# Steering the last eight rows of three pair stores to other DMA engines

**Profiler page.** One profiled execution on the slowest core, in us unless ns is written; L12 is line 12 of the kernel. 1 busy time (PEld: TensorE's weight loads), 2 busy tenths in 40 slices (PEclk: granted clock), 3 DMA queues, 4 the chain that ended last, 5 costly groups with the idle time before them and its releaser, 6 DMA issues.

```text
span 147.5 us, 5826 instructions
## 1 busy us (share of the span) xinstructions
PE 124.9 (85%) x2584; PEld 115.3 (78%) x2584; DVE 74.3 (50%) x179; ACT 69.7 (47%) x152; POOL 8.2 (6%) x18
## 2 busy tenths in 40 slices
PE   0899594967587999999998999999998999999640
PEld 0898594956576899989997899999987999999540
DVE  4144634327163646656563663746556566563540
ACT  3153370633353715565647337375565265644420
POOL 3000000000000033000000060000000400000000
PEclk9999999999999999999999999999999999999998
DMA  5999999999999999999999999999999999999965
GB/s 143 398 436 440 417 424 417 432 431 357 427 424 427 409 430 418 424 426 436 424 416 431 420 420 424 414 436 420 435 420 427 420 416 389 417 410 420 431 265 199
DMA packets 6633, 59.63 MB, mean 404 GB/s; under 512 B 961, under 2 KB 1497, under 8 KB 2784
## 3 DMA queue, kind: packets, MB, share of 16 engines
q1 hardware_dynamic: 5712, 57.34, 93.4%
q0 software_dynamic: 912, 2.16, 3.9%
HBM read 28.31 MB, written 31.19 MB: 403 GB/s over the span
## 4 chain that ended last, share of the span: by engine, by line
PE 81%; issue 7%; ACT 3%; DVE 3%; DMA 2%; DVEq 0%
PE gram_ps L216 38%; PE tr_ps L192 35%; PE tr_ps L232 8%; DMA tile_x<-in_x_dram 2%; DVE pairs L316 2%; ACT gram L299 1%; ACT xT L270 1%; ACT gram L294 1%; DVE gram L282 0%; ACT gram L278 0%; DVEq L47 0%; DVEq L309 0%
## 5 line engine op out<-in xcount | busy, mean ns | idle before, releaser
L192 PE MATMUL tr_ps<-ident,tile_x 128*128 128x128 f32 x432 | 56.8, 285 | 9.1 <-issue 4.5
L216 PE MATMUL gram_ps<-xT 128*53 128x52 f32 x2048 | 57.9, 214 | 5.6 <-issue 5.5
L216 PEld LDWEIGHTS gram_ps<-xT 128*53 128x53 f32 x2048 | 53.5, 129 | 11.2 <-issue 10.8
L192 PEld LDWEIGHTS tr_ps<-ident,tile_x 128*128 128x128 f32 x432 | 49.3, 146 | 11.4 <-issue 9.9
L270 ACT COPY xT<-tr_ps 128x512 f32<-128x512 f32 x64 | 39.3, 640 | 38.6 <-PE tr_ps L192 38.0
L270 DVE COPY xT<-tr_ps 128x384 f32<-128x384 f32 x64 | 34.6, 558 | 37.5 <-PE tr_ps L192 35.0
L294 DVE COPY gram<-gram_ps 117x416 f32<-117x416 f32 x16 | 9.5, 592 | 22.3 <-PE gram_ps L216 22.3
L299 DVE COPY gram<-gram_ps 26x416 f32<-26x416 f32 x32 | 18.7, 584 | 0.8
L294 ACT COPY gram<-gram_ps 117x416 f32<-117x416 f32 x15 | 7.6, 505 | 22.0 <-PE gram_ps L216 22.0
L232 PE MATMUL tr_ps<-ident,gram 117*128 117x117 f32 x104 | 14.0, 285 | 2.5 <-DVE gram L282 1.3
L232 PEld LDWEIGHTS tr_ps<-ident,gram 117*128 117x128 f32 x104 | 12.6, 207 | 4.0 <-DVE pairs L316 1.5
(11 more groups left out here) (5 smaller groups left out, 0.6 us busy)
## 6 DMA issues: line engine op xcount, KB each, us to landing
out_dram<-tile_x SPq DMA_DIRECT2D x16, 1728.0 KB, 34.4
tile_x<-in_x_dram SPq DMA_DIRECT2D x14, 1728.0 KB, 18.4
out_dram<-pairs POOLq DMA_DIRECT2D x3, 658.1 KB, 12.3
tile_x<-in_x_dram SPq DMA_DIRECT2D x3, 448.0 KB, 4.2
tile_x<-in_x_dram SPq DMA_DIRECT2D x1, 896.0 KB, 7.5
tile_x<-in_x_dram SPq DMA_DIRECT2D x1, 832.0 KB, 9.0
out_dram<-pairs SPq DMA_DIRECT2D x1, 702.0 KB, 4.3
tile_x<-in_x_dram SPq DMA_DIRECT2D x1, 384.0 KB, 5.7
```

The source lines that it names most:

```text
L192: last = nc.tensor.transpose(tr_ps[fill % 2][:, half, f - f0, :], tile_x[slot][:, f, :], ident[:])
L216: last = nc.tensor.matmul(gram_ps[g][HALF_ROW * h:HALF_ROW * h + half_rows, q, 0:half_cols], two.rearrange("p b f -> p (b f)")[:, 1:HALF * ...
```

**Timings so far.**

| what | value |
| --- | --- |
| time, median of 3 runs (lowest to highest) | 149.36 us (149.2 to 149.73) |
| the profiled execution's time | 149.34 us |
| its span in the profile | 147.5 us |
| PE busy | 124.9 us (85%) |
| DVE busy, ACT busy | 74.3 us (50%), 69.7 us (47%) |
| SyncE's DMA queue: packets, MB, share of 16 engines | 5712, 57.34, 93.4% |
| GpSimd's DMA queue: packets, MB, share of 16 engines | 912, 2.16, 3.9% |
| last wait of GpSimd's stores before they are issued | the pair copies of DVE |

**Reference program.**

```python
# embeddings: (2048, 27, 128) float32
interactions = jnp.einsum('bfd,bgd->bfg', embeddings, embeddings)
flat_interactions = interactions[:, _TRIU_I, _TRIU_J]      # 351 pairs
flat_embeddings = embeddings.reshape(B, -1)                # 3456 floats
return jnp.concatenate([flat_embeddings, flat_interactions], axis=1)
```

**Change tried.** The full part of each pair store, its rows and its bytes stay. The steering transfers change: ahead of the first part it is 5 rows for the first supertile as before, and for the other two a single element; ahead of the second part it is 8 rows in place of 4. By the round-robin order that the program counts on, the first part starts at DMA engine 5 in all cases and leaves out engine 4, as before, and the eight last rows go to engines 12 to 15 and 0 to 3 instead of 8 to 15.

```diff
             most = P - P // 16
             for s in range(supers - 1):
-                steer(2 * s, FIRST_ENGINE)
+                if s == 0:
+                    steer(0, FIRST_ENGINE)
+                else:
+
+                    pool.dma_start(steer_to[0:1, 2 * s, 0:1, 0:1], x[0:1, 0:1, 0:1]).then_inc(steered, 16)
                 for u in (units - 2, units - 1):
                     wait_fill_copied(pool, turn_fill(s, u))
                 store_pairs(s, 0, most)
-                steer(2 * s + 1, 9 - FIRST_ENGINE)
+                steer(2 * s + 1, 8)
                 store_pairs(s, most, P)
```

**Forecast.** TensorE's nearly gapless chain and then the last pair store, landing 4.3 us after issue, were taken to set the end. Adding 0 to 0.24 us either way at tile 9 and about 0 at the end gave 149.3 us, range 148.8 to 149.8.

**Effect.** Slower: a run takes 1.9% more time than it did.

The changed kernel took 152.21 us (median of 6 runs, 152.03 to 152.87) against 149.55 us for the kernel before (6 runs, 149.2 to 151.32). The ratio is 1.0187, with a 95% interval of 1.0158 to 1.0217: 1.9% slower. The profiled execution took 152.03 us, with a span of 150.2 us against 147.5 us before.

A forecast was written before the change was run, and what follows sets the result against it.

The forecast's parts named there:

- half of three times 43.9 KB changes engine, 0.7 us per engine at most: Pair stores: engines 0 to 3 each get one 5.5 KB row more per supertile, 8 to 11 one less; three rows 0.7 us.
- the steering rows are tiny and roughly cancel: Steering transfers ahead of the pair stores: fewer rows on the low engines, more on 8 to 11, roughly no net effect.
- the engines are alike: DMA: 16 engines move 354 GB/s at a 0.95 share, about 23 GB/s for one, so a 5.5 KB row takes 0.24 us.
- the backlog is nearly drained before the last store: Kernel's end: DMA share falls to 0.26 before the last store's packets at 144 us, so shifting 0.7 us changes about 0.
- At tile 9, 0 to 0.24 us: TensorE's gap before transposing tile 9, read as waiting for its load: that load may end up to 0.24 us sooner or later.
- The named way to a slower kernel: Engines 0 to 3 late: tile 9 lands 0.24 us later, last store's packets wait up to 0.5 us more, giving 150.1 us.

**Why the prediction was wrong.**

The main cause: one DMA engine, the one that the kernel counts as engine 4, ended the kernel alone. The change stopped it from being left out of the second and third pair stores, because a transfer of a single element does not turn the rotation of the DMA engines by one, as the program counts on. The chained packets fit a turn of zero; the times by themselves exclude only the turn of one. With steering of 9 and 8 rows in its place, and the last rows still on the engines that the change names, the kernel took 149.47 us beside 149.43 us; with the kernel before altered so that engine 5 is left out of the second and third pair stores in place of engine 4, it took 152.31 us, as the changed kernel does (152.21 us).

- **That half of three times 43.9 KB changes engine, 0.7 us per engine at most.** This is the step that failed. It took the placement from the count of steering rows, in which a single element counts as one, and did not ask what happens if it counts as none. In fact two portions of 44,928 B went to one engine, 3.8 us of its packets, five times the 0.7 us of the prediction, and the end, priced at about 0, grew by 2.7 us. Taking the two single-element transfers out of the changed kernel left its time at 152.1 us: they had not made the step of one.
- **That the steering rows are tiny and roughly cancel.** Their own bytes cost nothing that was measured: two transfers of 9 and 8 rows in place of each single element gave back the time of before. But a steering transfer is worth what it steers, 44.9 KB for each place in the rotation, and the prediction priced only the transfer.
- **That the engines are alike.** The prediction had only the mean of 16 engines, 0.95 of share at 354 GB/s. The engine that the kernel spares is slow: 586 ns against 521 to 523 ns for a 13,824 B packet from 72 to 86 us. That the kernel always left the same engine out was to be seen in its code. That this was the slow engine was to be seen in the trace: the five packets ahead of its tiny ones at the second pair store took 540 to 667 ns, and 516 to 531 ns for the engine left out after the change.
- **At the end, that the backlog is nearly drained before the last store.** A DMA share of 0.26 between 143 and 144 us was read as nearly empty for all. It was the few latest engines still at their tile stores, whose last report came at 144.96 us, and the last store ends when the latest engine has done its part. With one portion, 1.9 us, given to engine 4 the kernel took 0.65% or 1.0 us more, and with two, 3.8 us, 1.8% or 2.7 us: there was about 1 us of room, and 3.8 us did not fit in it.
- **At tile 9, 0 to 0.24 us.** The size held, 0.61 us where it was 0.64 us, but by luck: the wait was read as one for tile 9's load, and that load had landed at 65.45 us, 12.6 us before. In the gap TensorE's sequencer runs the branches of its loop, so a load 0.24 us later could not lengthen it. All of the loss lies behind the issue of the last store, where the last store takes 7.7 us and not 4.3 us, less 0.7 us by which TensorE happened to be early.
- **The named way to a slower kernel**, a last store whose packets wait behind added work on late engines, had the right mechanism in part. It put the work on engines 0 to 3 and at 0.7 us, which gave 150.1 us; the engine and the size were wrong for the reason above.

**What to carry to other kernels.**

When a change claims to place work on certain DMA engines, count what each engine gets in the trace before believing the count in the program: the engine that is left out betrays itself by its tiny packets, and a lone late engine by a DMA share of 0.06. Test a steering transfer by taking it out and by putting the rows it stands for in its place: here the time stayed at 152.1 us without it and fell to 149.47 us with 17 rows, one more than a full round. And a mean bandwidth over 16 engines prices no change of balance: the last transfer is as late as its slowest engine, so look at the last engine's report and not at the share.

**What the runs showed of the hardware.**

- The rotation of the DMA engines behind GpSimd's queue fits a move by as many engines as rows for the transfers of 3 to 9 rows, and none for a single element or for one row of two 16 B pieces; that it did not move by one for these two is shown by the times (152.1 to 152.22 us against 149.47 us), that it did not move at all by the chained packets alone. The Trainium skill's page "DMA: Bandwidth & Descriptors", section "Why a DMA increments its semaphore by 16 and not by 1", tells of consecutive engines from a round-robin cursor, of some copies that give each engine the partitions divided by 16 and rounded up, and of one engine for a `[1, 1]` scalar. The trace agrees with the division: 120 rows are 15 portions of eight, and three stores have 45 packets of 2808 B. For the single element the trace has more than one engine's packets: the changed kernel has 64 packets of 4 B more than without its two single elements, 32 for each, which is a completion count and one more packet for each of 16 engines.
- A row of two pieces was divided between two engines (two packets of 16 B, where a whole row on one engine is one packet of 32 B), which agrees with that section's rule that the outermost dimension longer than one sets the number of engines.
- One engine of the 16 is slower than the rest for stretches, 586 ns a packet between 72 and 86 us and 556 to 568 ns between 104 and 118 us in the kernels before and after, and level with them from 56 to 72 us (523 to 525 ns). It is there on both chips for which the runs name one. The same page, section "Latency and other measured facts", has engines 7 and 15 as usually slower and gives contention at their port as a guess. One slow engine is what the traces show; its number on the chip and what slows it are open, and no run was made for that.
